# Transposing attention probabilities two steps behind their scores instead of one, with three buffers

**Profiler page.** One profiled execution on the slowest core, in us unless ns is written; L12 is line 12 of the kernel. 1 busy time (PEld: TensorE's weight loads), 2 busy tenths in 40 slices (PEclk: granted clock), 3 DMA queues, 4 the chain that ended last, 5 costly groups with the idle time before them and its releaser, 6 DMA issues. The chain is left out here.

```text
span 2606.9 us, 48890 instructions
## 1 busy us (share of the span) xinstructions
PE 2024.6 (78%) x16960; PEld 1611.2 (62%) x16960; DVE 1465.3 (56%) x4378; ACT 853.8 (33%) x2161; POOL 756.2 (29%) x624
## 2 busy tenths in 40 slices
PE   1346895889989998999899899989998785317660
PEld 1246774768777776877777688778875554214440
DVE  2266543556666666676666766576756654425440
ACT  0234332433434342444343343434433341002110
POOL 1000010000504222231315050413405224448885
PEclk9978897999999999999999999999998997658775
DMA  3355492133514432342334143323400000018764
GB/s 114 114 202 188 159 314 77 66 120 100 147 57 128 118 108 67 107 128 73 98 93 122 47 123 102 94 69 84 120 1 9 6 3 10 6 34 143 116 105 68
DMA packets 171222, 250.31 MB, mean 96 GB/s; under 512 B 71401, under 2 KB 126639, under 8 KB 169852
## 3 DMA queue, kind: packets, MB, share of 16 engines
q10 hardware_dynamic: 43672, 153.59, 18.8%
q0 software_dynamic: 61584, 49.12, 9.1%
q1 hardware_dynamic: 65732, 44.55, 6.4%
HBM read 202.50 MB, written 86.53 MB: 111 GB/s over the span
## 5 line engine op out<-in xcount | busy, mean ns | idle before, releaser
L935 PE MATMUL Cb<-seq_hi,ring 128*128 128x174 f16 x4544 | 606.8, 243 | 25.1 <-DVE seq_lo L1578 7.9
L935 PE MATMUL Cb<-seq_lo,ring 128*128 128x174 f16 x2272 | 534.9, 243 | 0.0
L860 POOL DMA_INDIRECT slots_dram<-rows,slot_i x384 | 460.2, 1198 | 133.7 <-issue 133.7
L848 POOL TENSOR_TENSOR rstd<-ve,minus_half 115x3 f32<-115x3 f32 x64 | 70.3, 1098 | 1382.5 <-DVE ve L1642 829.3
L935 PEld LDWEIGHTS Cb<-seq_hi,ring 128*128 128x128 f16 x4544 | 410.0, 99 | 56.1 <-DVE seq_lo L1578 15.7
L935 PE MATMUL W<-area_k,qv 128*115 128x345 f32 (+1 forms) x1536 | 431.5, 479 | 14.8 <-DVE h L1829 8.8
L1416 ACT ACTIVATE area_h<-W,nmax 115x345 f32<-115x345 f32 x384 | 209.8, 546 | 647.5 <-DVE nmax L1891 629.6
L1891 DVE TENSOR_REDUCE nmax<-W 115x1 f32<-115x345 f32 x384 | 196.8, 513 | 269.0 <-PE W L935 233.8
L1107 PEld LDWEIGHTS W<-ident,area_h 115*115 115x115 f32 x1152 | 165.5, 182 | 115.8 <-ACT area_h L1416 45.4
L935 PEld LDWEIGHTS Cb<-seq_lo,ring 128*128 128x128 f16 x2272 | 224.3, 99 | 18.1 <-issue 0.8
L935 PE MATMUL W<-w2eT,area_h 128*115 128x128 f32 x1536 | 203.0, 284 | 33.8 <-DVE area_h L1813 27.8
(11 more groups left out here) (224 smaller groups left out, 3032.6 us busy)
## 6 DMA issues: line engine op xcount, KB each, us to landing
ring<-filters_dram ACTq DMA_DIRECT2D x252, 512.0 KB, 3.9
filters_dram<-ring ACTq DMA_DIRECT2D x36, 512.0 KB, 5.7
slots_dram<-in_empty_slots POOLq DMA_DIRECT2D x8, 1544.0 KB, 14.0
area_k<-slots_dram SPq DMA_DIRECT2D x64, 193.0 KB
band<-band_dram SPq DMA_DIRECT2D x64, 182.1 KB
slots_dram<-rows,slot_i POOLq DMA_INDIRECT x384
qv<-in_wc POOLq DMA_DIRECT2D x2, 1984.0 KB, 9.4
area_h<-in_wc POOLq DMA_DIRECT2D x2, 1984.0 KB, 12.9
```

Of the source, the lines that this page charges most:

```text
L848: pool.tensor_tensor(rstd[g][:, :], ve[g][:, :], minus_half[:, :], ALU.pow)\
L860: pool.indirect_dma_start(out=slots_d, out_offset=bass.IndirectOffsetOnAxis(ap=slot_i[:, m:m + 1], axis=0), in_=rows[:, m // 8, :], in_off ...
L935: return pe.matmul(o, l, r, start=start, stop=stop)
```

**Old kernel.**

- median of three runs: 2614.39 us (2596.23 to 2619.55)
- the profiled execution: 2608.64 us, span 2606.9 us
- TensorE matmul busy: 2024.6 us (78%)
- VectorE busy: 1465.3 us (56%)
- ScalarE busy: 853.8 us (33%)
- GpSimd busy: 756.2 us (29%)

**Reference program.**

```python
def _L0_attn_ref(x, gamma, beta, w_qkv, b_qkv, w_pos, w_out, b_out, u_bias, v_bias):
    ...
    qkv = xn @ w_qkv.T + b_qkv
    ...
    content = jnp.einsum('bhld,bhmd->bhlm', q + u_bias[None, :, None, :], k)
    pos_score = jnp.einsum('bhld,hmd->bhlm', q + v_bias[None, :, None, :], pos)
    attn = jax.nn.softmax((content + pos_score) * scale, axis=-1)
    out = jnp.einsum('bhlm,bhmd->bhld', attn, v)
    out = jnp.transpose(out, (0, 2, 1, 3)).reshape(b, l, h * dh)
    return out @ w_out.T + b_out

h = _L0_tok_ref(x, ...)       # 31-tap dynamic filter, 31-tap convolution 128 -> 512, selu, 512 -> 128
h = h + _L0_attn_ref(_layernorm(h, axis=-1), ...)
h = h + _L0_ffn_ref(_layernorm(h, axis=-1), ...)    # 8 experts of 256, top 2, and a shared one
h = h + _L1_attn_ref(_layernorm(h, axis=-1), ...)   # without a softmax
h = h + _L1_ffn_ref(_layernorm(h, axis=-1), ...)    # 64 experts of 64, top 8 in 4 of 8 groups
```

**Patch.** Unit u's probabilities are transposed at step u+2 instead of u+1, and `Pm` has three buffers instead of two. The copy to `PT`, the pair's products, the spread of the sums and the multiplication into `OT` each come one step later, and an iteration has 29 steps instead of 28. ScalarE's wait before it overwrites a buffer of `Pm` is for T(s-3) instead of T(s-2), and is left out where both uses have the same bank; the wait of a T for its bank is left out where the bank's previous use was an S of the same or an earlier unit. The planned durations of a bank change from 2.5 to 4 for S and from 9 to 13 for O. The plans of banks and of the convolution's pieces are made anew from these.

```diff
--- before.py
+++ after.py
@@ -75,7 +75,7 @@
 FRONT = 3
 PROJ = [("q", 0), ("k", 0), ("q", 1), ("q", 2), ("k", 1), ("q", 3), ("q", 4), ("k", 2), ("q", 5), ("q", 6),
         ("k", 3), ("q", 7), ("v", 0), ("v", 1), ("v", 2)]
-STEPS = UNITS + 4
+STEPS = UNITS + 5
 POINTS = FRONT + len(PROJ) + STEPS
 
 HEAD = 4
@@ -94,7 +94,7 @@
 
 def step_load(s):
 
-    t = 0.63 * (s < UNITS) + 0.32 * (1 <= s <= UNITS) + 2.5 * (pair_at(s, 2) is not None) + 1.36 * (s in DOWN_AT)
+    t = 0.63 * (s < UNITS) + 0.32 * (2 <= s <= UNITS + 1) + 2.5 * (pair_at(s, 3) is not None) + 1.36 * (s in DOWN_AT)
     return t + (0.45 if HID_AT.get(s, NHID) < 2 * E0 else 0.9 if s in HID_AT else 0)
 
 
@@ -183,8 +183,8 @@
 
 
 PROJ_US, KEEP_STEP = 1.7, 4.0
-KEEPS = {"ln": 3, "out0": 2, "q": 1.5, "k": 2.5, "v": 2, "gate0": 2, "S": 2.5, "T": 3, "hid": 4, "sg": 5, "su": 5,
-         "N": 4.5, "O": 9, "Y": 5}
+KEEPS = {"ln": 3, "out0": 2, "q": 1.5, "k": 2.5, "v": 2, "gate0": 2, "S": 4, "T": 3, "hid": 4, "sg": 5, "su": 5,
+         "N": 4.5, "O": 13, "Y": 5}
 
 
 def w_uses(attends, mixes):
@@ -201,12 +201,12 @@
         t = 6 + len(PROJ) * PROJ_US + s * KEEP_STEP
         if attends and s < UNITS:
             out.append((("S", s), t))
-        if attends and 1 <= s <= UNITS:
-            out.append((("T", s - 1), t + 0.7))
+        if attends and 2 <= s <= UNITS + 1:
+            out.append((("T", s - 2), t + 0.7))
         if mixes and s in HID_AT:
             out += [(u, t + 1.2) for u in hid_uses(HID_AT[s])]
-        if attends and pair_at(s, 2) is not None:
-            out += [((name, pair_at(s, 2)), t + 2.5) for name in "ON"]
+        if attends and pair_at(s, 3) is not None:
+            out += [((name, pair_at(s, 3)), t + 2.5) for name in "ON"]
         if mixes and s in DOWN_AT:
             out.append((("Y", DOWN_AT[s]), t + 3))
     return out
@@ -422,11 +422,11 @@
         psums = sb("psums", [A, H0, J])
         prec = sb("prec", [A, H0, J])
 
-        area_h = sb("area_h", [128, 8 * TOK + 4 * TOK])
+        area_h = sb("area_h", [128, 8 * TOK + 5 * TOK])
         hid = area_h[:, 0:4 * TOK].rearrange("p (j n) -> p j n", j=4)
         OT = area_h[:, 4 * TOK:8 * TOK].rearrange("p (j n) -> p j n", j=4)
         th = area_h[:, 8 * TOK:10 * TOK].rearrange("p (j n) -> p j n", j=2)
-        Pm = area_h[0:A, 10 * TOK:12 * TOK].rearrange("p (j n) -> p j n", j=2)
+        Pm = area_h[0:A, 10 * TOK:13 * TOK].rearrange("p (j n) -> p j n", j=3)
         RAW = PH * KT * 128
         stage = [qv[:, 0:RAW], area_h[:, 0:RAW]]
         phases = [s.rearrange("p (k r n) -> p k r n", k=KT, r=PH) for s in stage]
@@ -574,6 +574,9 @@
 
         def wait_freed(eng, ro, use):
 
+
+
+
             at = W_AT[ro.kind][0]
             uses = [u for u, _ in w_uses(*KINDS[ro.kind])]
             prev = next((v for v in reversed(uses[:uses.index(use)]) if at[v][0] == at[use][0]), None)
@@ -585,6 +588,8 @@
                 prev = next(v for v, _ in reversed(w_uses(*KINDS[ro.before])) if older[v][0] == at[use][0])
                 ago = 1
             name, k, behind = FREED[prev]
+            if ago == 0 and use[0] == "T" and prev[0] == "S" and prev[1] <= use[1]:
+                return
             sig = named[name]
             eng.wait_ge(sig.h, sig.at(back(ro.b, ago + behind), k))
 
@@ -1104,7 +1109,7 @@
 
             def turn_p(w, u):
                 for i in range(J):
-                    last = pe.transpose(w[0:A, i * A:(i + 1) * A], Pm[:, u % 2, i * A:(i + 1) * A], ident[0:A, 0:A])
+                    last = pe.transpose(w[0:A, i * A:(i + 1) * A], Pm[:, u % 3, i * A:(i + 1) * A], ident[0:A, 0:A])
                 return last
 
             def spread_sums(w, g):
@@ -1206,17 +1211,17 @@
                         h, j = s // J, s % J
                         step(ro, ("S", s), lambda w: mm(w[0:A, 0:TOK], Q[:, h, j * A:(j + 1) * A], KP[:, h, :]))
                     late(ro.l, s, ro.tl)
-                    if ro.a is not None and 1 <= s <= UNITS:
-                        pe.wait_ge(p_ready.h, p_ready.at(ro.a, s))
-                        step(ro, ("T", s - 1), lambda w: turn_p(w, s - 1))
+                    if ro.a is not None and 2 <= s <= UNITS + 1:
+                        pe.wait_ge(p_ready.h, p_ready.at(ro.a, s - 1))
+                        step(ro, ("T", s - 2), lambda w: turn_p(w, s - 2))
                     if ro.f is not None and s in HID_AT:
                         hidden(ro, HID_AT[s])
                     if ro.parity == 1 and ro.pair is not None and s == W2_STEP:
                         for r in range(2):
                             tok_out(ro.pair, r)
                     conv_at(ro, STEP0 + s)
-                    if ro.a is not None and pair_at(s, 2) is not None:
-                        attend_pair(ro, pair_at(s, 2))
+                    if ro.a is not None and pair_at(s, 3) is not None:
+                        attend_pair(ro, pair_at(s, 3))
                     if ro.f is not None and s in DOWN_AT:
                         down(ro, DOWN_AT[s])
 
@@ -1401,7 +1406,7 @@
                         act.activation(gl[:, :], gl[:, :], ACT.Exp).then_inc(gexp_out.h, 1)
                     conv_at(ro, FRONT + r)
                 for s in range(STEPS):
-                    g = pair_at(s, 3)
+                    g = pair_at(s, 4)
                     if ro.a is not None and g is not None:
                         bank = wait_full(act, ro, ("N", g))
                         if g >= 1:
@@ -1409,14 +1414,15 @@
                         act.activation(sums_b[:, :], bank[:, 0:TOK], ACT.Copy).then_inc(sums_spread.h, 1)
                     if ro.a is not None and s < UNITS:
                         bank = wait_full(act, ro, ("S", s))
-                        if s >= 2:
-
-                            wait_full(act, ro, ("T", s - 2))
+
+                        if s >= 3 and bank_of(ro, ("T", s - 3))[0] is not bank:
+
+                            wait_full(act, ro, ("T", s - 3))
                         act.wait_ge(nmax_ready.h, nmax_ready.at(ro.a, s + 1))
-                        act.activation(Pm[:, s % 2, :], bank[0:A, 0:TOK], ACT.Exp, bias=nmax[:, s % 2:s % 2 + 1],
+                        act.activation(Pm[:, s % 3, :], bank[0:A, 0:TOK], ACT.Exp, bias=nmax[:, s % 2:s % 2 + 1],
                                        accum_out=psums[:, s // J, s % J:s % J + 1]).then_inc(p_ready.h, 1)
-                    if ro.a is not None and 1 <= s <= UNITS:
-                        u = s - 1
+                    if ro.a is not None and 2 <= s <= UNITS + 1:
+                        u = s - 2
                         bank = wait_full(act, ro, ("T", u))
                         pt_used(act, ro, u)
                         act.activation(pt_of(u), bank[0:A, 0:TOK].rearrange("p (i a) -> p i a", i=J), ACT.Copy)\
@@ -1910,7 +1916,7 @@
                         phases_of_y(ro.next_pair)
                     if ro.parity == 1 and ro.next_pair is not None and s == W2_STEP + 2:
                         phases_split(ro.next_pair)
-                    g = pair_at(s, 4)
+                    g = pair_at(s, 5)
                     if ro.a is not None and g is not None:
                         dve.wait_ge(sums_spread.h, sums_spread.at(ro.a, g + 1))
                         bank = wait_full(dve, ro, ("O", g))
```

**After the run.** Slower: a run takes 1.0% more time than it did.

The kernel after takes 2631.5 us (median of ten runs, 2626.72 to 2639.69), the kernel before 2602.15 us beside it (2593.93 to 2619.55). The ratio is 1.0105, with a 95% interval of 1.0079 to 1.0131. The time lies above the range that was given, which ended at 2615 us. The profiled execution took 2631.62 us. Ratios compare undisturbed executions only; of all that follow one is left out by this, an execution of 5427.09 us in the run with new planned durations alone.

What follows compares the result with a forecast made beforehand. TensorE was taken to bound the loop, so only its idle time could be won: about 37 us of waits removed, some 13 us taken back, a gain of about 24 us. That gave 2614 - 24 = 2590 us, between 2562 and 2615.

Steps and rivals of the forecast that it cites:

- holds no new work but moves the convolution's pieces: Extra step per iteration: said to hold no new work and only move the convolution's matmuls; no cost was given for it.
- targeted waits: Two TensorE waits, transposes on their exponential and hidden products on O's bank; 26.5 + 11, about 37 us at most, removed.
- 26.5 us of transposes waiting for the exponential: TensorE's transpose waiting for its exponential; one more step between them was to remove nearly all of the 26.5 us.
- 22.3 us on O's bank: Hidden products waiting for the multiplication into OT to free O's bank; planning 13 instead of 9 was to remove half.
- The single case that the prediction read: Timeline example: maximum at 1104.13, exponential at 1104.67 taking 0.55, transpose at 1105.43; one more step, some 3 us, covers the delay.
- a third back: TensorE, no longer held at the transpose, comes earlier to other waits on VectorE, as the expert products'; some 13 us lost again.
- strongest way to the other side: New bank plan puts scores or hidden products behind banks VectorE frees late: 48 us lost, about 2638 us; slower by over 1%: 0.10.

**Why the prediction was wrong.**

The forecast was 24 us faster; the kernel became 1.05% slower, 27 us of 2602.

**The main cause: the new plan put the convolution's matmuls at worse places.** The prediction said that the extra step "holds no new work but moves the convolution's pieces", and priced this at nothing, without a reason. This was the step that failed. The planner counts a step without attention work as room for 43 more matmuls in each iteration, and the deferral moves the load of other steps too. In a pair of iterations, the matmuls planned for the end of the iteration rise from 151 to 166, and those between the scores fall from 509 to 500. With the change as it is but these matmuls put back at their old points, the kernel took 2613.96 us instead of 2631.5 us (ratios to before 1.0040 and 1.0105, with intervals that do not touch). With the step count alone changed it took 2637.28 us, and with the step count and the old points 2607.7 us. So the placement costs 17.5 us in the one and 29.6 us in the other.

How it costs is seen best in the traces of that second pair. Per pair of iterations, the end is longer by 3.3 us for 43 more matmuls, which take 3.3 us. The part with the projections and scores has 43 fewer and is not shorter (199.0 against 198.8 us), and TensorE's waits for the exponential and for the experts' hidden values are 25.4 us longer over the span: the matmuls taken from there had cost next to nothing, because TensorE would have waited. In the kernel as changed this is only a part of it. Its ends are 3.2 us longer than with the old points, for 16 more matmuls worth 1.2 us, and the wait for the shared expert's hidden values is 27.3 us against 15.5. Of its two kinds of iteration one is 3.5 us longer in the rest though it has 3 matmuls more, and the other 2.7 us shorter with 19 fewer. That the places cost 17.5 us is shown; which of the moved matmuls cost it, and whether the step or the moved loads sent them there, is not.

**Right: the targeted waits go.** The prediction said that nearly all of the 26.5 us of transposes waiting for the exponential would go, and half of the 22.3 us on O's bank. They fell from 26.5 to 3.4 us and from 23.6 to 2.1 us by the table of waits, the second by more than was forecast. The single case that the prediction read for the first, with an exponential at 1104.67 and transposes at 1105.43, shows the order of the work but no wait: those transposes follow a score that starts at 1104.59 and runs for 0.76 us.

**Wrong in size: "a third back".** The prediction took 13 us of the 37 us of removed waits back. The trace has 55.0 us of waits for the copy of transposed probabilities where there were 0.5, and 23.3 us more for experts' hidden values: more than was removed. TensorE's idle time as a whole rose by 17 us (582.3 to 599.5). With the convolution's matmuls at their old points, so that their part is out, the deferral still gains nothing: 1.0040 of before with it, and 1.0011 without it but with the same step count and planned durations. ScalarE copies the transposed block behind the newer unit's exponential, which waits for a maximum from VectorE, and the planned banks often put the next use right behind that block. The copy was as late in the kernel before, 1.09 us behind its transposes in the mean against 1.13 us, with 0.5 us of waits for it; the waits come with the new planned durations, which alone brought 36.5 us of them. The Trainium skill, PSUM — Partial Sum Buffer, section Engine vs sequencer instructions, says that the queues of ScalarE and VectorE are strictly first in, first out. The runs agree: with the copy issued ahead of the exponential the copy waits fell from 54.5 to 9.4 us. The time then went from 1.0040 to 1.0016 of before, 6 us (9 us by the medians), with overlapping intervals.

**The copy waits are not the main cause.** The same move of the copy in the kernel as changed took 2640.19 us, no better than 2631.5, with 21.9 us more on hidden values; its granted clock was lower too (0.892 to 0.897 against 0.899 to 0.905), which may hide a part of what the move is worth. A plan that keeps T's banks longer took 2644.03 us and made 39.6 us of waits of the transposes for an expert's addition. With the new planned durations alone, the kernel had 36.5 us of copy waits and was faster than before, 0.9967 (0.9952 to 0.9982). The names of the waits change more than their sum: with the matmuls at their old points the move of the copy took 45.1 us off the copy waits, and TensorE's idle time went from 578.8 to 579.0 us. TensorE, let go at one wait, arrives earlier at the next result, here the experts' hidden values (44.8 to 62.9 us).

**The strongest way to the other side was named for the wrong reason.** The prediction saw a possible loss in the bank plan, by banks that VectorE frees late: 48 us against 24, and 2638 us. The time was near that by luck. The new planned durations alone gain 8 us, and with the convolution's matmuls at their old points the deferral, the step and their bank plan cost 10 us together. Late banks there were, but it was ScalarE's copy that freed them.

**What stays open.** With the convolution's matmuls kept at their old points, the deferral, its bank plan and the 29 steps cost 10 us in sum. The step alone measured 1.0017 there, within its interval of nothing, and the new planned durations alone 0.9967, but both together 1.0011, so the parts do not simply add. How much of the rest is the deferral and how much the bank plan that follows from it was not separated. Nor was the clock: the median granted clock was 0.9025 in the ten executions of the kernel with the deferral and the old points, and 0.906 in the 19 of the kernel before beside them.

**What to carry to other kernels.**

Matmuls that fill waits are worth most where the waits are; a planner that spreads them by free time moves them to an empty step, where in these runs they only lengthened the program. When a change adds a step or shifts work in a software pipeline, count what stands between the dependent operations before and after, and try the change with the filler held fixed. A deferral that removes a named wait must be followed to the next thing that the freed engine needs: here the bank of the deferred product, whose reader stood behind the newer unit's slow operation, and the results of the same two engines. Judge such an edit by the engine's whole idle time and by the time of the program, and not by the wait that it removes.

**What the runs showed of the hardware.**

The busy share of TensorE did not rank these kernels. Two first lines of the pages, before and with 29 steps and the convolution's matmuls planned anew, busy us, share, instructions:

```profile
PE 2024.6 (78%) x16960; PEld 1611.2 (62%) x16960; DVE 1465.3 (56%) x4378; ACT 853.8 (33%) x2161; POOL 756.2 (29%) x624
```

```profile
PE 2024.4 (77%) x16960; PEld 1611.9 (61%) x16960; DVE 1464.6 (56%) x4378; ACT 854.4 (33%) x2161; POOL 749.8 (29%) x624
```

TensorE's busy times are the same to 0.2 us, and the spans of these two executions are 2606.9 and 2623.1 us (the medians are 1.35% apart by the ratio); only the idle time and its place tell them apart. The Trainium skill, Perfetto Trace Analysis, section Identifying the Most-Contended Engine, calls matmul busy time a poor measure of how close a kernel is to its limit, and these two rows agree in so far as it does not tell the faster kernel from the slower.

The granted clock goes with the time within one kernel. Of the 23 executions of the kernel before in the last round the fastest, 2589.37 us, had a mean of 0.912 and the slowest, 2614.96 us, one of 0.903. Which of the two drives the other no run shows. For the placement of the matmuls the clock is too small a part: the medians are 0.9015 and 0.9025 in the kernel as changed and with the old points, and 0.9055 and 0.908 in the two with only the step added. By 25.6 us for 0.009 of the clock, an estimate from those two executions, that is some 3 of the 17.5 us and 7 of the 29.6 us. The 8 to 10 us that the deferral seems to cost beyond that come with a median clock that is 0.0035 lower, so they cannot be told from it.
